# Paired self-attention: one PSUM bank of every odd step is copied by VectorE, and scatters, even normalisations and router pieces move

## The edit

In all pair steps from G = 1 on VectorE, not ScalarE, copies the first odd bank of transposed probabilities; from G = 28 on it copies both odd banks. ScalarE copies the even bank ahead of the exponentials in some steps. ScalarE normalises the even steps of G = 22 to 27 only (before: 20 to 31). The scatters get other places, ahead of or behind the odd normalisation. The cast of the expert numbers to f32 is left out. In the last group "rank" and "base" come at n = 5 instead of n = 5 late and 6, and in that step the scores of the next pair are made between the two.

```diff
@@ -194,7 +194,7 @@
         gT = shared([E + 1, GT])
         top = shared([128, NT, 8])
         topi = shared([128, NT, 8], mybir.dt.uint32)
-        topf = shared([128, NT, 8])
+        shared([128, NT, 8])
         Vc = shared([128, 2, TPG, 4 * HD], at=35 * 1024 + 512)
         cw = shared([128, HT, GT], at=0)
         lg = shared([128, NT, E])
@@ -459,32 +459,46 @@
         PAIRS = SU * NG // 2
         PPG = SU // 2
         FINISH = ("turn", "logits", "gates", "b2")
-        EVEN_ON_ACT = 5 * PPG // 2
+        EVEN_ON_ACT = range(22, 28)
+        LAST_PAIRS = range(28, PAIRS + 1)
+
+        def pool_normalised(u):
+            return u + 1 - len([G for G in EVEN_ON_ACT if 2 * G <= u])
+
+        def copied_by_vector(G, r):
+            return G in LAST_PAIRS or r == 0 and G >= 1
+
+        def copy_first(G):
+            g, n = divmod(G, PPG)
+            return 1 <= g < NG and (n in (5, 6) or n == 7 and g >= 2)
+
         EARLY_PIECE = {3: "turn", 7: "pick"}
         NEXT_PIECE = {6: "base"}
+        NEXT_LAST = {5: "rank"}
+        BASE_LAST = {5: "base"}
         MID_PIECE = {3: "logits", 6: "gates", 7: "b2"}
         LATE_PIECE = {5: "rank"}
         TAIL_AT = {0: "tokens0", 1: "tokens1", 2: "context", 3: "out", 6: "rms"}
 
-        def piece_of(table, G):
+        def piece_of(table, G, last=False):
 
             g, n = divmod(G, PPG)
             if not 1 <= g < NG or n not in table:
                 return []
             piece, fg = table[n], g - 1
-            if piece == "pick" and fg != NG - 2 or piece in ("rank", "base") and fg == 0:
+            if piece == "pick" and fg != NG - 2 or piece in ("rank", "base") and (fg == 0 or (fg == NG - 2) != last):
                 return []
             return [(piece, fg)]
 
         def early_pieces(G):
-            return piece_of(EARLY_PIECE, G)
+            return ([("tail", TAIL_AT[0], B - 1)] if G == 0 else []) + piece_of(EARLY_PIECE, G)
 
         def next_pieces(G):
-            return piece_of(NEXT_PIECE, G)
+            return piece_of(NEXT_PIECE, G) + piece_of(NEXT_LAST, G, True) + piece_of(BASE_LAST, G, True)
 
         def mid_pieces(G):
             g, n = divmod(G, PPG)
-            tail = [("tail", TAIL_AT[n], B - 1)] if g == 0 and n in TAIL_AT else []
+            tail = [("tail", TAIL_AT[n], B - 1)] if g == 0 and n and n in TAIL_AT else []
             outs = [("out", 1, g - 1)] if 1 <= g < NG and n == 1 else []
             return tail + outs + piece_of(MID_PIECE, G)
 
@@ -515,7 +529,7 @@
         COMBINE_AFTER = {DENSE_K + 8: 0, DENSE_K + 11: 1, DENSE_K + 14: 2, DENSE_K + 17: 3, DENSE_K + 20: 4, DENSE_K + 23: 5,
                          DENSE_K + 26: 6, DENSE_K + 28: 7, DENSE_K + 29: 8}
         STATS_AFTER = {DENSE_K + 15: 0, DENSE_K + 24: 1, DENSE_K + 30: 2}
-        SCATTER_AT = {22: 3, 23: 3, 24: 3, 25: 3, 26: 2, 27: 2, 28: 4, 29: 4, 30: 6, 31: 6}
+        SCATTER_AT = {22: (0, 3), 23: (3, 0), 24: (3, 0), 25: (3, 0), 26: (3, 0), 27: (3, 0), 28: (3, 1), 29: (2, 2), 30: (3, 2), 31: (3, 2)}
         EARLY_BATCHES = -(-(3 * SA + E) // 4)
         GATHER_FROM = SLOT_K + EARLY_BATCHES + 1
         NORMS = (0, 1, 2, 3)
@@ -535,10 +549,11 @@
         LAST_DONE = {what: i + 1 for i, what in enumerate(LAST_ORDER)}
         GATHERED = [(m_sc, 16 * 3 * ST)] + [(g_y[i], 0) for i in range(8)]
 
-        def scatters(G):
-
-            done = sum(n for at, n in SCATTER_AT.items() if at < G)
-            return range(done, done + SCATTER_AT.get(G, 0))
+        def scatters(G, second):
+
+            done = sum(sum(n) for at, n in SCATTER_AT.items() if at < G)
+            first, then = SCATTER_AT.get(G, (0, 0))
+            return range(done + first, done + first + then) if second else range(done, done + first)
 
         def expert_numbers_of(engine, first, count):
 
@@ -973,7 +988,7 @@
 
             def pair_step(G):
                 g, n = divmod(G, PPG)
-                if G < EVEN_ON_ACT:
+                if G < PAIRS and G not in EVEN_ON_ACT:
                     normalised_probs(2 * G)
                 if n == 2 and 1 <= g < NG:
                     finish("root", g - 1)
@@ -985,14 +1000,12 @@
                     cross_root(B - 1)
                 if G == 5:
                     cross_rms(B - 1)
-                if G < 30:
-                    for i in scatters(G):
-                        scatter(i)
+                for i in scatters(G, False):
+                    scatter(i)
                 if G < PAIRS:
                     normalised_probs(2 * G + 1)
-                if G >= 30:
-                    for i in scatters(G):
-                        scatter(i)
+                for i in scatters(G, True):
+                    scatter(i)
                 for step in halves_of(G)[1:]:
                     pool.wait_ge(s_xu, spare_count(step) + 1)
                     rotate(step[1] // 4, step[1] // 2 % 2)
@@ -1297,33 +1310,38 @@
                     last = act.activation(xnr[:, n, :], ao[:, n, :], ACT.Copy, scale=rms[:, 1, n:n + 1])
                 last.then_inc(s_xnr, 1)
 
+            def even_copied(G):
+                act.wait_ge(c_t, 3 * (G - 1) + 1)
+                if G >= 2:
+                    act.wait_ge(c_pv, G - 1)
+                act.activation(PTc[:, 0, 0, :], bank[4], ACT.Copy).then_inc(c_pt[0], 1)
+
             def pair_step(G):
                 g, n = divmod(G, PPG)
+                if copy_first(G):
+                    even_copied(G)
                 if G < PAIRS:
                     exps(2 * G, (0, 1))
+                if G >= 1 and not copy_first(G):
+                    even_copied(G)
+                if G >= 2:
+                    keep(G - 2)
                 if n == 4 and 1 <= g < NG:
                     finish("router", g - 1, None)
-                if G >= 1:
-                    act.wait_ge(c_t, 3 * (G - 1) + 1)
-                    if G >= 2:
-                        act.wait_ge(c_pv, G - 1)
-                    act.activation(PTc[:, 0, 0, :], bank[4], ACT.Copy).then_inc(c_pt[0], 1)
-                if G >= 2:
-                    keep(G - 2)
-                for piece, fg in early_pieces(G):
-                    if piece == "turn":
-                        finish(piece, fg, spare_place((piece, fg)))
+                for step in early_pieces(G):
+                    if step[0] == "turn":
+                        finish(step[0], step[1], spare_place(step))
                 if n == 2 and 1 <= g < NG:
                     finish("squares", g - 1, None)
                 if G < PAIRS:
                     exps(2 * G + 1, (1, 0))
                 if G >= 1:
-                    for i, r in enumerate((0, 1)):
-                        act.wait_ge(c_t, 3 * (G - 1) + 2 + i)
+                    for r in [r for r in range(2) if not copied_by_vector(G, r)]:
+                        act.wait_ge(c_t, 3 * (G - 1) + 2 + r)
                         act.activation(PTc[:, 1, r, :], bank[5 - r], ACT.Copy).then_inc(c_pt[1 - r], 1)
                 for fg in scale_step(G):
                     scaled(fg)
-                if EVEN_ON_ACT <= G < PAIRS:
+                if G in EVEN_ON_ACT:
                     act.wait_ge(c_ri, 2 * G + 1)
                     for r in range(2):
                         for mm in range(2):
@@ -1759,14 +1777,12 @@
                     dve.wait_ge(m_st, n0 + 7)
                     for i in range(g * TPG, (g + 1) * TPG):
                         last = nc.vector.max_index(topi[:, i, :], top[:, i, :], lg[:, i, :])
-                    last.then_inc(m_st, 1)
-                    dve.wait_ge(m_st, n0 + 8)
-                    nc.vector.tensor_copy(topf[:, tiles, :], topi[:, tiles, :]).then_inc(m_st, 1)
+                    last.then_inc(m_st, 2)
                 if piece == "choose":
                     dve.wait_ge(m_st, n0 + 9)
                     for j in range(3):
                         last = nc.vector.tensor_tensor(oneh[:, j, tiles, :], expf[:, :].unsqueeze(1).to_broadcast([128, TPG, E]),
-                                                       topf[:, tiles, j:j + 1].to_broadcast([128, TPG, E]), ALU.is_equal)
+                                                       topi[:, tiles, j:j + 1].to_broadcast([128, TPG, E]), ALU.is_equal)
                     last.then_inc(m_st, 1)
                     dve.wait_ge(m_st, n0 + 10)
                     nc.vector.tensor_tensor(gate[:, tiles, 0:E], oneh[:, 0, tiles, :], oneh[:, 1, tiles, :], ALU.add).then_inc(m_st, 1)
@@ -1839,10 +1855,19 @@
 
             def pair_step(G):
                 g, n = divmod(G, PPG)
+                if G == 0:
+                    read_spare(halves_of(0)[0])
+                    for step in early_pieces(0):
+                        read_spare(step)
                 if G < PAIRS:
                     inverted(2 * G)
                 if G >= 1:
                     for step in late_pieces(G - 1):
+                        read_spare(step)
+                if n == 5 and g == NG - 1:
+                    finish("choose", g - 1)
```

(63 more changed lines are left out.)

## What the kernel has to compute

```python
xn = _rmsnorm(x, gamma1)
q, k, v = ...                                  # (b, 16, 256, 64), q and k rotated by _rope
scores = jnp.einsum('bhqd,bhkd->bhqk', q, k) * scale
scores = jnp.where(causal, scores, -jnp.inf)
attn = jax.nn.softmax(scores, axis=-1)
ctx = jnp.einsum('bhqk,bhkd->bhqd', attn, v)
attn_out = ctx @ o_w + o_b + xn
an = _rmsnorm(attn_out, gamma2)
aff = jax.nn.softmax(an @ router_w + router_b, axis=-1)
topv, topi = jax.lax.top_k(aff, 3)             # of 31 experts
gates = jnp.sum(jax.nn.one_hot(topi, 31) * topv[..., None], axis=-2)
```

## Baseline

| what | value |
| --- | --- |
| median of 3 runs | 857.13 us (852.86 to 858.25) |
| profiled execution, its own time | 854.95 us |
| its span | 853.2 us, mean granted TensorE clock 0.976 |
| busy over the span: TensorE, VectorE, ScalarE, GpSimd | 776.9 us (91%), 653.1 (77%), 603.7 (71%), 545.8 (64%) |
| self-attention, about 450 to 730 us | first and last start of the matmuls of the values (L2493): 454.5 and 729.3 us |
| copy of one bank by ScalarE (L1323), 128x512 from PSUM | 582 ns, x64 |
| chain that ended last, by engine | PE 53%, POOL 19%, DVE 11%, issue 8%, ACT 7% |

### One profiled run, no edit

The page is one execution under the profiler, slowest core; times in us unless marked ns, Lnnn a source line. Parts: engine busy times, 40 slices in busy tenths (PEclk is TensorE's granted clock), DMA queues, the critical chain, the costliest instruction groups (busy, mean ns, idle before and its releaser), DMA issues.

```text
span 853.2 us, 17234 instructions
## 1 busy us (share of the span) xinstructions
PE 776.9 (91%) x5325; PEld 534.0 (63%) x5325; DVE 653.1 (77%) x2377; ACT 603.7 (71%) x1521; POOL 545.8 (64%) x618
## 2 busy tenths in 40 slices
PE   5899999998979999999979999899989987989995
PEld 2344444444556777777637687678757766879774
DVE  3788888889978888889967876876786654464688
ACT  4587787786489999999755767675877876455345
POOL 4888888887764233333467886675859786664663
PEclk9799999999989999999999999999999998999998
DMA  8300000000005111100122232222222245265212
GB/s 242 122 2 0 1 1 0 1 0 1 0 2 150 57 57 56 40 2 2 44 56 63 63 75 51 66 64 62 57 61 74 63 137 161 88 186 144 67 41 72
DMA packets 57851, 51.88 MB, mean 61 GB/s; under 512 B 11586, under 2 KB 43042, under 8 KB 57762
## 3 DMA queue, kind: packets, MB, share of 16 engines
q1 hardware_dynamic: 55394, 46.05, 19.6%
q0 software_dynamic: 2304, 4.72, 1.9%
q10 hardware_dynamic: 64, 0.02, 0.0%
HBM read 21.66 MB, written 12.32 MB: 40 GB/s over the span
## 4 chain that ended last, share of the span: by engine, by line
PE 53%; POOL 19%; DVE 11%; issue 8%; ACT 7%; ACTq 0%; DVEq 0%; POOLq 0%
PE psum L2115 5%; PE psum L2282 5%; DVE area L1526 4%; PE psum L2143 4%; PE psum L2132 4%; PE psum L2344 4%; PE psum L2422 3%; PE psum L2442 3%; PE psum L2165 3%; POOL area L972 3%; POOL area L886 3%; PE psum L2493 3%; PE psum L1999 2%; POOL area L883 2%; POOL rT L751 2%
## 5 line engine op out<-in xcount | busy, mean ns | idle before, releaser
L1289 ACT ACTIVATE area<-area,negmax 128x128 f32<-128x128 f32 (+1 forms) x256 | 113.0, 446 | 65.8 <-DVE negmax L1526 65.8
L972 POOL TENSOR_TENSOR area<-area,rinv 128x1024 f32<-128x1024 f32 (+1 forms) x52 | 81.7, 1570 | 58.5 <-DVE rinv L1838 58.3
L1137 ACT ACTIVATE area<-area,negmax 128x256 f32<-128x256 f32 x256 | 108.8, 505 | 0.0
L1526 DVE CUSTOM_DVE_ANT_0 area<-psum,area 128x256 f32<-128x256 f32 x256 | 93.2, 420 | 18.3 <-PE psum L2100 17.5
L1512 DVE SCALAR_TENSOR_TENSOR area<-psum,ccol,cs 128x1024 f32<-128x1024 f32 x64 | 82.0, 1281 | 17.7 <-PE psum L2143 17.4
L1526 DVE CUSTOM_DVE_ANT_0 area<-psum,maskc 128x128 f32<-128x128 f32 (+1 forms) x256 | 73.6, 353 | 17.2 <-PE psum L2165 16.9
L2115 PE MATMUL psum<-ident,area 128*128 128x128 f32 x512 | 71.2, 279 | 8.8 <-DVE area L1568 7.3
L2143 PE MATMUL psum<-area,qkw 128*128 128x512 f32 x128 | 67.3, 607 | 6.9 <-DVE area L1512 5.4
L2115 PEld LDWEIGHTS psum<-ident,area 128*128 128x128 f32 x512 | 57.2, 143 | 18.3 <-issue 11.2
L2282 PE MATMUL psum<-area 128*128 128x512 f32 x128 | 63.6, 600 | 1.0
L777 POOL TENSOR_TENSOR ve<-mv,eps_o 128x2 f32<-128x2 f32 x8 | 1.6, 196 | 92.6 <-DVE mv L1494 92.6
(11 more groups left out here) (315 smaller groups left out, 2101.0 us busy)
## 6 DMA issues: line engine op xcount, KB each, us to landing
area<-area SPq DMA_DIRECT2D x256, 64.0 KB
slot_out<-area SPq DMA_DIRECT2D x17, 256.0 KB, 2.3
area<-slot_in SPq DMA_DIRECT2D x8, 512.0 KB, 4.0
slot_in<-gate SPq DMA_DIRECT2D x5, 768.0 KB, 4.6
area<-in_L_ffn_re_w SPq DMA_DIRECT2D x14, 256.0 KB, 4.0
area<-in_mask_BxSxS_ik SPq DMA_DIRECT2D x8, 256.0 KB, 4.2
area<-in_L_attn_W SPq DMA_DIRECT2D x5, 256.0 KB, 6.5
area<-in_x SPq DMA_DIRECT2D x4, 256.0 KB, 3.3
```

Source lines behind the costliest of these rows:

```text
L972: pool.tensor_tensor(p4, p4, rinv[:, u % 4, 0:4].unsqueeze(2).to_broadcast([128, 4, w]), ALU.mult).then_inc(c_pn, 1)
L1137: last = act.activation(P[:, n % 4, r, mm, :], P[:, n % 4, r, mm, :], ACT.Exp, bias=negmax[:, n % 4, r, mm:mm + 1], scale=-1.0)
L1289: last = act.activation(Pc[:, u % 4, r, mm, 0:w], Pc[:, u % 4, r, mm, 0:w], ACT.Exp, bias=negmax[:, u % 4, r, mm:mm + 1], scale=-1.0, accu ...
L1526: return nc.vector.tensor_tensor_reduce(out=dst, in0=scores, in1=mask, scale=scale, scalar=HIGHEST, op0=ALU.add, op1=ALU.min, accum_out=low)
```

## Timing with the edit

Change in run time: +0.7%.

The changed kernel took 861.65 us (median of 12 runs, 859.16 to 864.31), against 856.66 us for the kernel before on the same chips (12 runs): a ratio of 1.007, with a 95% interval of 1.0052 to 1.0089. It is slower by 5.0 us by the medians and by about 6 us by the ratio. The prediction was 851 us, between 841 and 861, with 0.46 for a change within 1%.

The account below looks back on a forecast made before the run. TensorE bounds the ordinary part; in the last pairs GpSimd's ordered work runs through the chain. Terms -2.8 - 5 + 2 + 1 gave about -5 us, set to -6 with a steadier clock: 851 us, between 841 and 861.

Parts of the forecast that it names:

- in the ordinary part TensorE is the limit: Self-attention, 470 to 500 us: TensorE busy 29.0 of 30 us, so a copy moved from ScalarE to VectorE cannot shorten anything.
- the first scatters wait 2.8 us for the slot numbers: Last group, GpSimd: the first three scatters go behind the odd normalisation, so their wait no longer delays it; gain 2.8 us.
- the spread scatters, the earlier ranks and ScalarE's two copies fewer: Last pairs: together they gain 5 us, most of the 6.1 us TensorE lacks after 680 us; odd copies 0.58 us each.
- even normalisations back on GpSimd: Last four pairs: 4 x 1.00 us more on GpSimd, half charged as it also waits for inverted sums; cost 2 us.
- VectorE's copies cost 1 us: VectorE: at least 31 copies of an estimated 0.6 us, 18.6 us of work, mostly in slack; cost 1 us.
- The way to the other side: All 31 steps: copies delay every maximum, 0.4 us each; 12 us lost against 6 won, 863 us; no separate chance given.
- the removed cast: Cast of the expert numbers to f32 left out: worth a few tenths of a us, not in the written sum.
- the clock a little steadier: Granted clock: a little steadier, named in setting the total at -6 us after a sum of about -5 us.

## Looking back

### Why the prediction was wrong

The main cause of the outcome is the new placing of the 36 scatters that GpSimd issues: with the old places alone put back the kernel took 856.0 us, a ratio of 1.0002 (0.9988 to 1.0016) to the kernel before, against 1.0070 (1.0052 to 1.0089) for the change. (A difference "by the ratios" is that of two such ratios, times 856 us.) GpSimd does its work in one fixed order, and TensorE's transposes wait for its normalisations. The change puts more work ahead of the odd normalisations of the late pairs, and the time between their starts grows with the count of what stands between:

| kernel | pair 22 to 28: scatters, even normalisations | us | pair 28 to 30: the same | us |
| --- | --- | --- | --- | --- |
| before | 17, 0 | 57.5 | 4, 0 | 14.0 |
| changed, scatters and even normalisations put back | 17, 0 | 58.4 | 4, 0 | 16.9 |
| changed, scatters put back | 17, 1 | 60.0 | 4, 2 | 19.2 |
| changed, scatters and late ranks and base put back | 17, 1 | 60.1 | 4, 2 | 19.2 |
| changed, late ranks and base put back, five scatters later | 21, 1 | 63.7 | 3, 2 | 17.7 |
| changed, even normalisations put back | 21, 0 | 62.8 | 8, 0 | 22.7 |
| changed | 21, 1 | 63.8 | 8, 2 | 24.7 |

Four scatters at 1.27 us from start to start are 5.1 us; the table shows 3.7 to 4.4 us for four of them up to pair 28 and 5.5 to 5.8 us behind it, and 1.0 to 1.6 us for one normalisation up to pair 28. Up to pair 28 GpSimd waits for other engines for only 4.6 of the 63.8 us. Three of the four additional scatters there had stood just ahead of pair 22's normalisation before the change, so that stretch alone overstates what they cost: counted from the values of pair 20, pair 28's normalisation came after 69.5 us before, 76.1 us in the changed kernel and 74.5 us with the scatters put back. Pair 30's came after 83.5, 100.8 and 93.6 us. So most of what the placing cost arose between pairs 28 and 30. In the kernel before, six scatters stood behind the odd normalisation of pair 30, where GpSimd would have waited for the next row sums anyway: the sixth ended at 720.1 us, and the next inverted sums were there at 719.8 us.

Two other single edits took most of the loss back as well: the even normalisations back on ScalarE (1.0014), and the late ranks and base with five scatters moved behind pair 30 (1.0016). Their intervals overlap that of the scatters alone, so it is likely, but not shown, that the scatters weigh more than the normalisations. What the three share is less work on GpSimd ahead of those normalisations. Their gains do not add.

Point by point:

- Said: in the ordinary part TensorE is the limit, and a moved copy cannot shorten anything. Right between 470 and 500 us, where TensorE is busy 28.99 us in both kernels. In some steps that also carry router pieces it did not hold: there a step took 7.3 us, and 7.8 us with the copies back on ScalarE.
- Said: the first scatters wait 2.8 us for the slot numbers and no longer delay the odd normalisation behind them, 2.8 us won. Wrong in the reason, and the gain did not last. In the kernel before, the slot numbers were ready at 635.2 us and the inverted sums of the same step only at 637.1 us, so the wait for the numbers delayed nothing; running the three scatters did, by 2.2 us. In the changed kernel the odd normalisation went first and waited 6.3 us for the sums, and the three scatters then stood between it and the next one, which came 12.1 us later, not 8.1.
- Said: the spread scatters, the earlier ranks and ScalarE's two copies fewer win 5 us at the end. This is the step that failed, and the prediction had read its own evidence past it: it said that GpSimd runs through the chain there, then counted the scatters moved into that chain as a gain. The spread cost 5.8 us by the ratios (1.0070 to 1.0002). The earlier ranks were worth about 1.5 us, with intervals that overlap: with the scatters put back and the ranks early the ratio was 1.0002, with the scatters put back and the ranks late 1.0019. ScalarE's work did fall, from 25.5 to 11.7 us between 680 and 710 us, but TensorE's fell there too, from 23.9 to 21.3 us; what moving both copies was worth in the last pairs was not tried alone.
- Said: even normalisations back on GpSimd cost 2 us, half of their 4 us, because GpSimd also waits for row sums. Under-sized. Put back on ScalarE alone they were worth 4.8 us by the ratios, and there were six, not four, with those of G = 20 and 21. With the scatters put back as well only about 1.5 us are left of it, within the noise, so the two costs do not add.
- Said: VectorE's copies cost 1 us. No run contradicts it. They took about 680 ns each, 24.9 us for 37, and with those of pairs 0 to 26 back on ScalarE the time was 1.3 us lower by the ratios, with intervals that overlap. The way to the other side that the prediction named, the copies costing 0.4 us in every step and 863 us in all, came within 1.4 us of the measured 861.65 us by luck: its cause was wrong, as pairs 0 to 20 became faster, not slower.
- Said: the removed cast is worth a few tenths. With it put back the time was 1.5 us higher by the ratios, with intervals that overlap. In the kernel before, such a cast took 1.35 us where it met GpSimd's normalisation and 0.24 us elsewhere.
- Said: the clock a little steadier, 1 us. Wrong: from 680 to 710 us the granted clock was 0.75 on average, with 0.94 before.
- Not seen at all: the first step (2.4 us sooner; TensorE's wait for VectorE in it fell from 2.97 to 1.13 us) and 5.2 us won between the values of pairs 0 and 20, of which 2.4 us come back as a loss between 20 and 21. With the cast put back this stretch took 169.1 us and with the copies put back 168.5 us, in place of 167.5 us; the rest was not isolated.

What stays open: with scatters and even normalisations put back the profile, one of the fastest executions of that kernel, still shows 103.4 us for pairs 20 to 31, against 100.8 us before. ScalarE's order, the exponentials behind the even copy at n = 5 to 7, may be part of it (2.3 us when undone alone), but this was not tried together with the other two. Nor was it tried to give ScalarE back the two odd banks that VectorE copies from G = 28 on.

### What to carry to other kernels

When a trace shows an engine running through the chain without gaps, count the operations between two of its landmarks and price every move into that stretch in full; a move out of a wait that was there anyway wins nothing. Choose the landmarks so that work which only crossed one of them is not counted as added. Work that looks bunched (six scatters in a row) can be sitting in exactly the wait that hides it. An idle gap of 8 us on an engine is not a cause until something that shortens it also shortens the time: with VectorE's inverted sums taken earlier, GpSimd normalised pair 29 5.8 us sooner after pair 28, and pairs 27 to 31 still took 39.8 us (39.6 in the changed kernel).

### What the runs showed of the hardware

**VectorE operations took longer beside GpSimd's normalisation.** The same three comparisons of 128x124 elements with two inputs in SBUF took 0.67 us at 619 us in the changed kernel, and 1.50 us at 700 us, where GpSimd's normalisation ran beside them. After, VectorE:

```profile
619.01 0.67 DVE L1784 TENSOR_TENSOR area<-expf,area 128x124 f32<-128x124 f32 x3
...
700.04 1.50 DVE L1784 TENSOR_TENSOR area<-expf,area 128x124 f32<-128x124 f32 x3
```

Of the twelve such comparisons in the kernel one took 1,125 ns, with a median of 280, and the normalisation beside it took 1.18 us in place of 1.04. The cast of the kernel before did the same: 1.35 us at 617.7 us, beside an odd normalisation that ended at 619.0 us, and 0.24 us at 695 us. Before:

```profile
617.70 1.35 DVE L1764 CAST area<-area 128x32 f32<-128x32 uint32 x1
...
695.24 0.24 DVE L1764 CAST area<-area 128x32 f32<-128x32 uint32 x1
```

```profile
617.11 1.90 POOL L972 TENSOR_TENSOR area<-area,rinv 128x1024 f32<-128x1024 f32 x1 [4.06 <-DVE rinv L1838]
```

The Trainium skill, page "SBUF — State Buffer", section "SBUF: two separate sides", says that these two engines share a pair of SBUF ports, held by one instruction as a whole while the other blocks, and names VectorE operations in a 2-port mode and those with two SBUF inputs as the ones concerned. The trace agrees for the comparisons, which have two SBUF inputs. The cast has only one, and no run here shows in which mode it ran; it ended when the normalisation did, within 0.1 us.

**A scatter costs more of GpSimd than its span.** It shows 0.96 us, but consecutive ones start 1.27 us apart, with 0.30 us of issue between them, and the second number is nearer to what the table above shows for one more scatter (0.9 to 1.5 us). The Trainium skill, page "Perfetto Trace Analysis", section "GPSIMD Engine Instruction", advises the spacing of starts for such instructions; the trace bears it out.

**The clock fell twice in the late pairs of the changed kernel, each time around a standstill of TensorE.** Two waits, after (start us, us, what, idle before):

```profile
689.47 1.97 PE L2505 MATMUL psum<-ident,area 128*128 128x128 f32 x8 [3.29 <-POOL area L987]
...
702.74 0.26 PE L2392 MATMUL psum<-area,below 128*128 128x124 bf16 x1 [3.11 <-issue]
...
711.19 2.05 PE L2526 MATMUL psum<-area 128*64 128x128 f32 x24
```

The granted clock was 1.00 until the first standstill, fell during it, and was 0.50 (1.2 GHz, the lower of the two levels) from 689 to 695 us; it was back at 1.00 from 696 us on, and 0.50 again from 703 to 712 us, behind the second. The matmuls of the value product at 711 us took 2.05 us in place of 1.53. In the kernel before, TensorE stood still for 1.86 us ahead of 689.4 us, and the clock was 0.50 from 691 to 693 us. From 680 to 710 us that makes 0.75 on average in the changed kernel and 0.94 before. With scatters and even normalisations put back it was 0.94 too. So the matmuls behind these waits ran slower on top of the waits; how much of the 6 us this is was not isolated.
